# LSTM passes of a graph block: x and the weights split on GpSimd, a ring of buffers, a wider first pass, no hardware loops

## The edit

GpSimd makes both parts of x for every item, into a ring of three pairs of buffers (two in pass 1), and releases a buffer on the last gate's product of the item that used it. It also splits the weights: those of pass 1 during the graph layers, those of the next pass after the last x of a pass, from a DMA of that pass's weights alone. Pass 1 takes items of 1024 columns: two products per gate into a pair of adjacent PSUM banks, one gate function, one multiplication each over 1024 columns; the pairs are four slots in rotation, and the last tanh of an item is put between two gates of the next. The loops over turns are unrolled in Python, so every wait is on a constant and every address is static. Lines that only rename a semaphore or an operand are left out below.

```diff
         NT = sb("NT", [P, 2, B])
-        banks = [ctx.enter_context(nc.psum_tensor(f"bank{i}", [P, 512], F32)) for i in range(8)]
+        psum = ctx.enter_context(nc.psum_tensor("bank", [P, 8 * 512], F32))[:, :]
+        banks = [psum[:, i * 512:(i + 1) * 512] for i in range(8)]
...
         finish_rstd("2")
         take = carve()
-        lstm_sb = take(LSTM_COLS)
-        at = SKIPS * 8 * D
-        bih, bhh = lstm_sb[:, at:at + 4 * SKIPS], lstm_sb[:, at + 4 * SKIPS:at + 8 * SKIPS]
+        lstm_w = [take(2, 2, 4 * D, dt=F32R) for _ in range(2)]
+        lstm_raw = take(2, 4 * D)
+        lstm_b = take(8 * SKIPS)
+        bih, bhh = lstm_b[:, 0:4 * SKIPS], lstm_b[:, 4 * SKIPS:8 * SKIPS]
         bias_g = take(4 * SKIPS)
         take = carve()
...
             def _(sp):
-                sp.dma_start(lstm_sb, lstm).then_inc(s_lstm, 16)
+                for t in range(2):
+                    sp.dma_start(lstm_raw[:, t, :], lstm[:, t * SKIPS * 4 * D:(t * SKIPS + 1) * 4 * D]).then_inc(s_lstm, 16)
+                sp.dma_start(lstm_b, lstm[:, SKIPS * 8 * D:LSTM_COLS]).then_inc(s_lstm, 16)
+            @block.gpsimd
+            def _(pool):
+                pool.wait_ge(s_lstm, 48)
+                nc.gpsimd.tensor_copy(lstm_w[0][:, 0], lstm_raw).then_inc(w_high, 1)
+                pool.wait_ge(w_high, 1)
+                nc.gpsimd.tensor_tensor(lstm_w[0][:, 1], lstm_raw, lstm_w[0][:, 0].bitcast(F32), ALU.subtract)
...
         free()
-        take = carve()
-        gates = [[take(W) for _ in range(4)] for _ in range(2)]
-        unused = take(SKIPS)
-        cell = [take(W) for _ in range(2)]
-        xs = [[take(W, dt=F32R) for _ in range(2)] for _ in range(2)]
-        hs = [[take(W, dt=F32R) for _ in range(2)] for _ in range(2)]
-        ws = take(2, 2, 4 * D, dt=F32R)
...
         for p in range(1, SKIPS + 1):
+            take = carve()
             nw = P // p
-            nbc = {1: 4, 2: 8, 3: 8, 4: 16}[p]
+            nbc = {1: 8, 2: 8, 3: 8, 4: 16}[p]
             n = nbc * nw
             turns = B // nbc // 2
...
+            ws, ws_next = lstm_w[(p - 1) % 2], lstm_w[p % 2]
+            gates = [[take(n) for _ in range(4 if p > 1 else 3)] for _ in range(2)]
+            cell = [take(n) for _ in range(2)] if p > 1 else None
+            XS = 3 if p > 1 else 2
+            xs = [[take(n, dt=F32R) for _ in range(2)] for _ in range(XS)]
+            hs = [[take(n, dt=F32R) for _ in range(2)] for _ in range(2)] if p > 1 else None
...
+            items = [(it, j, u) for it in range(turns) for j in range(p) for u in range(2)]
+            def at_step(it, j, u):
+                return Y3[:, (it * 2 + u) * nbc:(it * 2 + u + 1) * nbc, j:j + (nw - 1) * p + 1:p]
...
-                w_high = sem(f"l{p}_w_high")
-                w_low = sem(f"l{p}_w_low")
...
-                xs_high = steps(f"l{p}_xs_high", 2 * p)
-                xs_low = steps(f"l{p}_xs_low", 2 * p)
...
-                    return it * (2 * p) + (2 * j + u)
+                xs_high, xs_low = sem(f"l{p}_xs_high"), sem(f"l{p}_xs_low")
+                raw_loaded, next_high, next_low = sem(f"l{p}_raw"), sem(f"l{p}_next_high"), sem(f"l{p}_next_low")
+                done = [sem(f"l{p}_done{k}") for k in range(4)]
...
+                @block.sync
+                def _(sp):
+                    if p < SKIPS:
+                        for t in range(2):
+                            at = (t * SKIPS + p) * 4 * D
+                            sp.dma_start(lstm_raw[:, t, :], lstm[:, at:at + 4 * D]).then_inc(raw_loaded, 16)
+                @block.gpsimd
+                def _(pool):
+                    for m, (it, j, u) in enumerate(items):
+                        if m >= XS:
+                            pool.wait_ge(done[o_], m - XS + 1)
+                        nc.gpsimd.tensor_copy(by_batch(xs[m % XS][0]), at_step(it, j, u)).then_inc(xs_high, 1)
+                        pool.wait_ge(xs_high, m + 1)
+                        nc.gpsimd.tensor_tensor(by_batch(xs[m % XS][1]), at_step(it, j, u),
+                                                by_batch(xs[m % XS][0]).bitcast(F32), ALU.subtract).then_inc(xs_low, 1)
+                    if p < SKIPS:
+                        pool.wait_ge(raw_loaded, 32)
+                        nc.gpsimd.tensor_copy(ws_next[:, 0], lstm_raw).then_inc(next_high, 1)
+                        pool.wait_ge(next_high, 1)
+                        nc.gpsimd.tensor_tensor(ws_next[:, 1], lstm_raw, ws_next[:, 0].bitcast(F32),
+                                                ALU.subtract).then_inc(next_low, 1)
+                if p == 1:
+                    SLOTS1 = 4
+                    gate_of = (i_, g_, o_)
+                    def pair_of(s):
+                        s %= SLOTS1
+                        return psum[:, s * 1024:(s + 1) * 1024]
+                    @block.tensor
+                    def _(pe):
+                        for m, _item in enumerate(items):
+                            pe.wait_ge(xs_low, m + 1)
+                            for kk, k in enumerate(gate_of):
+                                s = 3 * m + kk
+                                if s >= SLOTS1:
+                                    before = s - SLOTS1
+                                    pe.wait_ge(ready[gate_of[before % 3]], before // 3 + 1)
+                                for h in range(2):
+                                    c = slice(h * 512, (h + 1) * 512)
+                                    last = product(pair_of(s)[:, c], weights(0, 0, k), weights(1, 0, k),
+                                                   xs[m % XS][0][:, c], xs[m % XS][1][:, c], True, True)
+                                last.then_inc(done[k], 1)
+                    @block.scalar
+                    def _(act):
+                        def last_tanh(m):
+                            act.wait_ge(cell_ready, m + 1)
+                            nc.scalar.activation(gates[m % 2][1], gates[m % 2][0], ACT.Tanh).then_inc(tcell_ready, 1)
+                        for m, _item in enumerate(items):
+                            if m >= 2:
+                                act.wait_ge(hid_ready, m - 1)
+                            for kk, k in enumerate(gate_of):
+                                act.wait_ge(done[k], m + 1)
+                                nc.scalar.activation(gates[m % 2][kk], pair_of(3 * m + kk),
+                                                     ACT.Tanh if k == g_ else ACT.Sigmoid, bias=bias_of(k))\
+                                    .then_inc(ready[k], 1)
+                                if kk == 1 and m >= 1:
+                                    last_tanh(m - 1)
+                        last_tanh(len(items) - 1)
+                    @block.vector
+                    def _(dve):
+                        def output(m):
+                            it, j, u = items[m]
+                            dve.wait_ge(ready[o_], m + 1)
+                            dve.wait_ge(tcell_ready, m + 1)
+                            nc.vector.tensor_tensor(at_step(it, j, u), by_batch(gates[m % 2][2]),
+                                                    by_batch(gates[m % 2][1]), ALU.mult).then_inc(hid_ready, 1)
+                        for m, _item in enumerate(items):
+                            dve.wait_ge(ready[i_], m + 1)
+                            dve.wait_ge(ready[g_], m + 1)
+                            nc.vector.tensor_tensor(gates[m % 2][0], gates[m % 2][0], gates[m % 2][1], ALU.mult)\
+                                .then_inc(cell_ready, 1)
+                            if m >= 1:
+                                output(m - 1)
+                        output(len(items) - 1)
+                    free()
+                    continue
+                def active(j):
...
-                def over_items(eng, body):
-                    with eng.Fori(0, turns - 1) as it:
-                        for j in range(p):
-                            for u in range(2):
-                                body(it, j, u, True)
-                    for j in range(p):
-                        for u in range(2):
-                            body(turns - 1, j, u, j + 1 < p)
+                def nth(k, m):
...
                 @block.tensor
                 def _(pe):
-                    for k in range(4):
-                        done[k].open(pe)
-                    pe.wait_ge(w_high, 1)
-                    pe.wait_ge(w_low, 1)
-                    def body(it, j, u, more):
-                        m = item(it, j, u)
-                        pe.wait_ge(xs_low.sem, xs_low.done(m))
+                    for m, (it, j, u) in enumerate(items):
+                        pe.wait_ge(xs_low, m + 1)
                         for k in active(j):
-                            before = of_gate(k, it, j, u) - 2
-                            pe.wait_ge(ready[k].sem, ready[k].done(before))
-                            w = slice(k * D, (k + 1) * D)
```

(169 more changed lines are left out.)

## The program it belongs to

```python
for p in range(1, MAX_SKIP + 1):              # MAX_SKIP = 4
    nw = Tv // p                              # Tv = 128
    wins = h[:, :nw * p, :].reshape(Bv * nw, p, Hd)
    last = _lstm_last(Wih[p - 1], Whh[p - 1], bih[p - 1], bhh[p - 1], wins)
    idx = jnp.arange(nw) * p + (p - 1)
    h = h.at[:, idx, :].set(last.reshape(Bv, nw, Hd))

def step(carry, x_t):                         # p steps, from zero
    h, c = carry
    g = x_t @ Wih.T + h @ Whh.T + bias
    i, f, gg, o = jnp.split(g, 4, axis=-1)
    c = sigmoid(f) * c + sigmoid(i) * tanh(gg)
    h = sigmoid(o) * tanh(c)
```

## The kernel as it stood

| what | before |
|---|---|
| time, median of three | 2849.39 us |
| span of the profiled execution | 2847.5 us |
| busy over the span: PE, DVE, ACT, POOL | 2368.5, 2164.7, 1700.3, 612.7 us |
| LSTM gate functions (L1377), 504 times | 295.3 us busy, 640 ns mean |
| low part of x (L1410), DVE | 691 ns median of 144 |
| high part of x (L1370), ACT | 659 ns median of 112 |
| 128x1024 cast elsewhere on POOL (L1578), 9 times | 1060 ns mean |
| passes 2 to 4: PE waits for L1410 | 46.6 us, 37 times, longest 7.8 us |
| last matmul of pass 1 starts, first of pass 2 starts | 1230.78, 1238.94 us |
| last matmul of pass 2 starts, first of pass 3 starts | 1371.90, 1379.51 us |

### Profiler output for the unedited kernel

The page is one execution under the profiler, slowest core; times in us unless marked ns, Lnnn a source line. Parts: engine busy times, 40 slices in busy tenths (PEclk is TensorE's granted clock), DMA queues, the critical chain, the costliest instruction groups (busy, mean ns, idle before and its releaser), DMA issues. The chain is left out here.

```text
span 2847.5 us, 52537 instructions
## 1 busy us (share of the span) xinstructions
PE 2368.5 (83%) x13188; PEld 1954.8 (69%) x13188; DVE 2164.7 (76%) x5293; ACT 1700.3 (60%) x2826; POOL 612.7 (22%) x600
## 2 busy tenths in 40 slices
PE   3997986999999999789898996827777799999950
PEld 3995953888888889567797773315565577777740
DVE  7666965778788865777787889776665699999969
ACT  1551333888888734778787873403333488888840
POOL 0000000000000000000000002217777456666640
PEclk7997997999999999999999995858888899999975
DMA  3000000910000000000000001001111122222239
GB/s 138 0 0 0 0 18 21 226 28 0 0 0 0 0 30 0 0 0 0 1 0 1 0 1 38 29 13 52 50 49 50 45 79 80 78 81 81 77 89 313
DMA packets 135205, 118.83 MB, mean 42 GB/s; under 512 B 13040, under 2 KB 119664, under 8 KB 133872
## 3 DMA queue, kind: packets, MB, share of 16 engines
q1 hardware_dynamic: 113136, 73.60, 10.1%
q0 software_dynamic: 17408, 36.21, 3.8%
q10 hardware_dynamic: 4608, 8.39, 0.8%
HBM read 54.12 MB, written 64.03 MB: 41 GB/s over the span
## 5 line engine op out<-in xcount | busy, mean ns | idle before, releaser
L251 PE MATMUL bank<-t 128*128 128x512 f32 (+1 forms) x2008 | 833.3, 415 | 82.4 <-DVE t L1410 70.7
L252 PE MATMUL bank<-t 128*128 128x512 f32 (+1 forms) x2008 | 784.0, 390 | 0.0
L253 PE MATMUL bank<-t 128*128 128x512 f32 (+1 forms) x2008 | 783.1, 390 | 0.0
L251 PEld LDWEIGHTS bank<-t 128*128 128x128 f32 x2008 | 391.9, 195 | 191.8 <-issue 67.8
L253 PEld LDWEIGHTS bank<-t 128*128 128x128 f32 x2008 | 390.2, 194 | 77.2
L252 PEld LDWEIGHTS bank<-t 128*128 128x128 f32 x2008 | 392.3, 195 | 54.5
L1377 ACT ACTIVATE t<-bank,t 128x512 f32<-128x512 f32 (+1 forms) x504 | 295.3, 640 | 89.2 <-PE bank L253 66.0
L1979 POOL DMA_INDIRECT outs_scratch<-t x288 | 297.1, 1031 | 212.2 <-DMA outs_scratch<-t 103.2
L1744 POOL DMA_INDIRECT rows_scratch<-t x256 | 263.9, 1031 | 188.0 <-DVE t L1781 107.2
L2099 ACT ACTIVATE t<-bank,t 128x512 f32<-128x512 f32 x288 | 197.7, 686 | 45.0 <-PE bank L253 44.6
L1134 POOL COPY t<-t 128x24 f32 x32 | 20.4, 639 | 912.8 <-PEq L77 488.9
(11 more groups left out here) (240 smaller groups left out, 4120.9 us busy)
## 6 DMA issues: line engine op xcount, KB each, us to landing
rows_scratch<-fill SPq DMA_DIRECT2D x72, 264.0 KB, 6.1
t<-rows_scratch SPq DMA_DIRECT2D x72, 264.0 KB, 2.9
t<-outs_scratch SPq DMA_DIRECT2D x64, 256.0 KB, 4.2
X<-xT_dram SPq DMA_DIRECT2D x8, 1024.0 KB, 14.0
out_dram<-X ACTq DMA_DIRECT2D x32, 256.0 KB, 3.9
t<-ffn_dram SPq DMA_DIRECT2D x9, 512.0 KB, 3.5
outs_scratch<-t POOLq DMA_INDIRECT x288, 2.3
rows_scratch<-t POOLq DMA_INDIRECT x256, 2.3
```

Source lines behind the costliest of these rows:

```text
L251: nc.tensor.matmul(dst, w_low, x_high, start=start, stop=False)
L252: nc.tensor.matmul(dst, w_high, x_low, start=False, stop=False)
L253: return nc.tensor.matmul(dst, w_high, x_high, start=False, stop=stop)
```

## Timing with the edit

New time over old: 1.024, so slower.

The changed kernel took 2916.47 us (median of 4 runs, 2912.84 to 2919.6) against 2846.93 us for the kernel before beside it: ratio 1.024, 95% interval 1.0226 to 1.0254. It is slower by about 70 us, where 45 us less were forecast. The profiled execution has a span of 2914.4 us. The first 1130 us hold the same work in both kernels but for a first weight split on GpSimd (24.6 us busy there in place of 21.4); the time was lost in the four LSTM passes.

A forecast was written before the change was run, and what follows sets the result against it. The prediction took TensorE as busiest in the last three LSTM passes and ScalarE in the first; gains of 17 + 27 + 4.5 = 48.5 us, rounded down to 45, gave 2804 us, range 2788 to 2830.

The forecast's parts named there:

- GpSimd's split would be free: LSTM passes: GpSimd's 2.35 us subtraction plus 1.06 us copy, 3.4 us per 1024-column item, fits in TensorE's 4.1 us.
- rounding 48.5 us down to 45: Sum over the four LSTM passes: 17 + 27 + 4.5 = 48.5 us gain, rounded down to 45 for contention.
- The way named for a slower end: GpSimd beside busy VectorE takes twice its lone time; first pass 112 us, others GpSimd-bound, about 2880 us; chance slower 0.07.
- removing the stalls brings some 45 us: LSTM passes: a split made buffers ahead by otherwise idle GpSimd, with the wider first pass, saves 45 us in all.
- the 17 us forecast: First pass: 1024-column items, ScalarE 64 to 71 us plus 12 us head and tail; about 80 instead of 97.8 us.
- the estimate (1.0 to 1.1): First pass: a ScalarE operation of 1024 columns takes 1.0 to 1.1 us, so 64 need 64 to 71 us.
- The shorter pass starts, put at 4.5 us: Pass starts: the weight split leaves the path, 1.5 us times three, 4.5 us.
- The 27 us for stalls inside the passes: Last three passes: of 32 us lost inside, mostly TensorE waiting for VectorE's subtraction, 27 are won.
- the losses of 11, 13 and 8 us: Last three passes: time lost inside against the columns' need, after some 8 us idle end and start per pass.
- That TensorE is the busiest engine in passes 2 to 4: Last three passes: TensorE busy 126.6 of 140.7, 145.9 of 164.0 and 150.8 of 165.0 us.

## Review

### Why the prediction was wrong

The main cause: GpSimd's copy and subtraction of x read SBUF while VectorE runs operations with two SBUF inputs, and each holds the other up. With the later splits of x simply left out, the changed kernel took 2806.7 us, a ratio of 0.9873 to the kernel before; with GpSimd doing the same two operations on a tensor that no engine waits for, it took 2902.4 us, a ratio of 1.0221. The changed kernel stands at 2916.5 us and 1.024, so 95% of the distance is this hold-up. The rest lies in the first pass, 101.2 us against 94.2, and its cause stays open.

- **The step that failed: GpSimd's split would be free, and rounding 48.5 us down to 45 was enough for contention.** The forecast set GpSimd's durations measured alone (1.06 + 2.35 us for 1024 columns) against TensorE's 4.1 us, found that they fit, and left VectorE's durations as they were. They do fit; GpSimd spent most of its idle time waiting for TensorE. But VectorE's 512-column operations with two inputs grew from 0.69 to means of 0.77 to 1.18 us, and its copy from 0.43 to 0.79 us. They lie on the chain from a gate to the hidden state and on to the next step's products: ScalarE's tanh of the cell waited 225 us for VectorE, against 90 us with the later splits left out (64.6 + 25.8), and TensorE's weight loads waited 66.7 us for the split hidden state, against 12.0 us. With these waits TensorE's granted clock was lower too, 0.93 in pass 2 where it was 0.98 with the later splits left out.
- **The way named for a slower end had the right engines and the wrong path.** It priced GpSimd beside a busy VectorE at twice its lone time and let the passes be paced by late x, for 2880 us. That sum does not follow from its price either: 32 items at 3.6 us are 115 us in pass 2 and again in pass 4, less than the 120 and 147 us of TensorE's matmuls, so only the first pass would have lengthened. GpSimd's 512-column pair did take 2.82 us (1.18 + 1.64). Late x was small: in passes 2 to 4 GpSimd's strided work on unused data gave 157.3, 186.3 and 191.0 us where the change gave 157.8, 186.3 and 191.5. The damage went through VectorE, which that price left out, and a chance of 0.07 was too low for it.
- **That removing the stalls brings some 45 us: right in kind, too large in size.** With the later splits left out the kernel gained 35.5 us (2806.7 against 2842.2). Pass 1 gained 14.8 of the 17 us forecast; ScalarE's 1024-column operations start 0.95 to 1.01 us apart where they follow each other without a gap, at the low end of the estimate (1.0 to 1.1). Passes 2 to 4 gained 8.3, 7.3 and 3.4 us, 19.0 in place of 31.5. The shorter pass starts, put at 4.5 us, gave next to nothing: TensorE's idle time before passes 2, 3 and 4 was 7.78 + 7.22 + 7.20 = 22.2 us before and 9.97 + 5.48 + 6.01 = 21.5 us in that run. The 27 us for stalls inside the passes gave the other 18.3. Of the 46.6 us that matmuls waited for VectorE's subtraction, 22.2 lay at the starts, so only 24.4 were there to be won inside; and the losses of 11, 13 and 8 us don't come out of the lengths less 120, 140 and 147 us less 8 us each, which gives 12.7, 16 and 10.
- **The rest of the change cost nothing in total.** With the split of x back on ScalarE and VectorE, and the ring, the wide first pass and the unrolled loops kept, the kernel took 2842.0 us, a ratio of 0.9961. There the wide first pass, with both parts of x on VectorE, lost 10 us and the later ones gained 14.3.
- **That TensorE is the busiest engine in passes 2 to 4 did not protect the time.** It stayed the busiest after the change, with 135.0, 151.3 and 162.1 us. But its matmuls need 120 us in pass 2 at the full clock, and the change took 157.8 us there.

The Trainium skill, page "SBUF — State Buffer", section "Who interferes with whom", names this pair: a two-input VectorE instruction against a GpSimd instruction that reads SBUF, not one that only writes. The runs agree with both halves. With the split of x back on ScalarE and VectorE, and GpSimd filling buffers for 326 us beside them, VectorE's two-input operations stayed at a median of 0.69 us and the kernel at 2849.4 us; with GpSimd copying and subtracting unused data in place of the filling it took 2950.4 us.

### What to carry to other kernels

An idle GpSimd is not free room for elementwise work on SBUF beside a busy VectorE: before moving work there, count the VectorE operations with two SBUF inputs, or copies within SBUF, that will run at the same time, and ask whether they lie on a chain. Price the move with GpSimd's duration added to theirs, and at the real step between elements. A stand-in tells the price before the move is made: the same operations, at the same steps and paced by the same semaphore, on data that nobody waits for. Here dense data in the stand-in showed only 65% of the loss, and the real steps 95%.

### What the runs showed of the hardware

- VectorE and GpSimd take turns on such operations rather than share a rate: in pass 2 of the changed kernel 51 two-input operations of VectorE that were held up ended 0.54 to 0.56 us after the GpSimd operation they had met, whatever time they had begun.
- GpSimd's copy of 512 columns took 0.63 us at every second column and 1.08 us at every fourth, its subtraction 1.29 and 1.51 us. The Trainium skill, page "GPSIMD Engine Reference", section "Performance pitfalls for Q7 kernels", puts such a jump in reads at a step of more than 8 bytes; 8 and 16 bytes lie on its two sides, and the trace agrees in kind: 336 columns at every third took 0.61 us, so 1.8 ns a column at 12 bytes, against 1.2 at 8 and 2.1 at 16.
- Such steps are not GpSimd's trouble alone. In the kernel before, VectorE's subtraction for the low part of x took 0.69 us for 512 columns at every second and 1.07 us at every fourth, ScalarE's copy 0.66 and 1.12 us.
- GpSimd's memsets held up VectorE's copies a little (427 to 475 ns at 512 columns) and left its two-input operations at a median of 0.69 us.
- TensorE's granted clock fell to its lower level after TensorE had waited 2.0 to 3.5 us inside passes 2 and 4, in the kernel with GpSimd's strided work on unused data.
